# Attention sums copied out of PSUM by ScalarE before VectorE divides them

**Profiler page.** One profiled execution on the slowest core, in us unless ns is written; L12 is line 12 of the kernel. 1 busy time (PEld: TensorE's weight loads), 2 busy tenths in 40 slices (PEclk: granted clock), 3 DMA queues, 4 the chain that ended last, 5 costly groups with the idle time before them and its releaser, 6 DMA issues.

```text
span 932.3 us, 31440 instructions
## 1 busy us (share of the span) xinstructions
PE 885.4 (95%) x14413; PEld 535.0 (57%) x14413; DVE 604.6 (65%) x637; ACT 705.6 (76%) x795; POOL 822.4 (88%) x464
## 2 busy tenths in 40 slices
PE   6787999999999999999999999999999999999984
PEld 3322665666656566666656666666566665666551
DVE  4676767666666766676766667676666666674414
ACT  5677878878777878787787778787887877787853
POOL 6656998999999998999999989999899999999980
PEclk9889999999999999999999999999999999999997
DMA  8000000000000000000000000000000000000000
GB/s 206 1 1 1 2 2 2 2 3 2 2 2 2 2 2 3 2 2 2 2 2 3 2 2 2 3 2 3 2 2 2 2 2 2 26 2 2 2 2 23
DMA packets 8012, 7.86 MB, mean 8 GB/s; under 512 B 1416, under 2 KB 6792, under 8 KB 7880
## 3 DMA queue, kind: packets, MB, share of 16 engines
q1 hardware_dynamic: 7448, 4.67, 2.0%
q10 hardware_dynamic: 432, 1.18, 0.4%
HBM read 5.33 MB, written 0.52 MB: 6 GB/s over the span
## 4 chain that ended last, share of the span: by engine, by line
PE 69%; POOL 17%; DVE 8%; ACT 4%; issue 1%; DMA 1%; DVEq 0%; ACTq 0%; POOLq 0%
PE sc L642 21%; POOL prob_lo L440 17%; PE accs L676 10%; PE mx L518 9%; PE accs L678 8%; PE accs L681 8%; DVE part_max L1098 4%; PE sc L662 4%; PE accs L502 2%; ACT V L867 2%; PE accs L504 1%; PE accs L506 1%; ACT prob L918 1%; DVE V L1089 1%; ACT prob L874 1%
## 5 line engine op out<-in xcount | busy, mean ns | idle before, releaser
L440 POOL TENSOR_TENSOR prob_lo<-prob 128x1024 bf16<-128x1024 f32 (+1 forms) x416 | 763.2, 1865 | 54.7 <-ACT prob L918 52.4
L1098 DVE TENSOR_REDUCE part_max<-mx 128x1 f32<-128x1024 f32 x363 | 443.8, 1223 | 223.3 <-PE mx L518 222.8
L918 ACT ACTIVATE prob<-sc 128x1024 f32<-128x1024 f32 (+1 forms) x416 | 396.9, 1006 | 139.0 <-PE sc L662 139.0
L676 PE MATMUL accs<-V,prob 128*128 128x65 bf16 x3264 | 306.2, 193 | 10.6 <-POOL prob_lo L440 8.4
L678 PE MATMUL accs<-V,prob 128*128 128x64 bf16 x3264 | 304.2, 194 | 0.0
L676 PEld LDWEIGHTS accs<-V,prob 128*128 128x128 bf16 x3264 | 228.0, 98 | 65.9 <-issue 33.6
L642 PE MATMUL sc<-q_hi,K 64*128 64x512 bf16 (+1 forms) x1664 | 245.3, 373 | 0.0
L678 PEld LDWEIGHTS accs<-V,prob 128*128 128x128 bf16 x3264 | 232.3, 97 | 0.0
L681 PE MATMUL accs<-V,prob_lo 128*128 128x65 bf16 x3264 | 231.2, 193 | 0.0
L936 ACT CAST sc<-shift 128x1024 f32<-128x1024 bf16 x192 | 188.4, 981 | 6.1
L642 PE MATMUL sc<-q_lo,K 64*128 64x512 bf16 (+1 forms) x832 | 156.5, 373 | 0.0
(11 more groups left out here) (232 smaller groups left out, 520.3 us busy)
## 6 DMA issues: line engine op xcount, KB each, us to landing
V<-in_ctx_dram ACTq DMA_DIRECT2D x3, 384.0 KB, 6.7
V<-in_ctx_dram SPq DMA_DIRECT2D x3, 384.0 KB, 8.5
V<-in_x_dram SPq DMA_DIRECT2D x2, 256.0 KB, 7.3
K<-in_L_xattn_Wo_dram SPq DMA_DIRECT2D x2, 256.0 KB, 9.5
ctx_lo<-in_x_dram SPq DMA_DIRECT2D x1, 512.0 KB, 4.8
V<-in_L_xattn_Wq_dram SPq DMA_DIRECT2D x1, 256.0 KB, 7.8
out_dram<-xnT_lo SPq DMA_DIRECT2D x1, 256.0 KB, 2.3
out_dram<-V SPq DMA_DIRECT2D x1, 256.0 KB, 2.3
```

Source lines behind the costliest of these rows:

```text
L440: pool.tensor_tensor(prob_lo[:, s, :], prob[:, s, :], prob_hi[:, s, :], ALU.subtract).then_inc(lo_pool, 1)
L676: pe.matmul(acc4[:, qt, :], hi, V[:, off:off + DH + 1], start=t == 0 and qt == 0, stop=False, skip_group_check=True)
L918: act.activation(p, sc[step % 2][:, :, 0:score_columns(step)], ACT.Exp, scale=SCALE).then_inc(p_ready, 1)
L1098: return dve.tensor_reduce(part_max[:, qts[0], piece:piece + 1], b[:, :, :], AX.XY, ALU.max)
```

**Timings so far.**

| what | value |
|---|---|
| median of 3 runs | 931.72 us (931.35 to 935.99) |
| profiled execution: its own time, span | 934.08 us, 932.3 us |
| TensorE matmuls (PE) | 885.4 us busy, 95% |
| GpSimd (POOL) | 822.4 us, 88% |
| ScalarE (ACT) | 705.6 us, 76% |
| VectorE (DVE) | 604.6 us, 65% |
| chain that ended last | PE 69%, POOL 17%, DVE 8%, ACT 4% |
| mean granted clock of TensorE | 0.985 |
| division: reciprocal, multiply (x16) | 172 ns, 425 ns |
| ScalarE copy of 64x256 f32 out of PSUM (L922) | 0.36 us |
| VectorE tensor_scalar: 128x4, 128x512 from SBUF | 0.17 us, 0.48 us |

**Computes.**

```python
def reference(x, ctx_768, ...):
    # q = (x @ Wq), k = (context @ Wk), v = (context @ Wv), 8 heads of 64
    # x is 1 x 1024 x 128, the context 1 x 6404 x 96
    x = x + _L0_xattn_ref(_layernorm(x, axis=-1), ctx_768, ...)
    x = x + _L0_ffn_ref(_layernorm(x, axis=-1), ...)
    return x

def _L0_xattn_ref(x, context, Wq, Wk, Wv, Wo, bo):
    ...
    sim = jnp.einsum('bihd,bjhd->bhij', q, k) * SCALE
    attn = jax.nn.softmax(sim, axis=-1)
    out = jnp.einsum('bhij,bjhd->bihd', attn, v).reshape(B, Nq, H * D)
    return out @ Wo + bo
```

**Change tried.** ScalarE copies the four rows of 65 sums of the group before from PSUM to `o_sum` in SBUF, in block 1 ahead of that block's exponentials. TensorE's first products of the new group wait for that copy instead of for VectorE's multiply. VectorE divides from the copy, with four `tensor_scalar` multiplies of 64 columns each in place of one multiply of 256 columns by a broadcast operand. For the last group nothing is copied: VectorE still divides from PSUM, in the four-part form.

```diff
--- before.py
+++ after.py
@@ -189,6 +189,7 @@
         gateT_lo = sb("gateT_lo", [P, 4, P], BF16)
         uoT = sb("uoT", [P, P], F32)
         o_norm = sb("o_norm", [P, QT, DH], F32)
+        o_sum = sb("o_sum", [P, QT, DH + 1], F32)
         oT = sb("oT", [P, QG], BF16)
         yT = sb("yT", [P, NQ], F32)
         part_max = sb("part_max", [P, QT, PIECES], F32)
@@ -281,6 +282,7 @@
         lo_pool = sem("lo_pool")
         pv_done = sem("pv_done")
         fin_step = sem("fin_step")
+        sums_kept = sem("sums_kept")
         y_rows = sem("y_rows")
         x1_step = sem("x1_step")
         xn2_ready = sem("xn2_ready")
@@ -666,7 +668,7 @@
             def p_times_v(step):
                 g = step // STEPS
                 if step % STEPS == 0 and g > 0:
-                    pe.wait_ge(fin_step, 2 * g)
+                    pe.wait_ge(sums_kept, g)
                 pe.wait_ge(lo_pool, step + 1)
                 for i, n in enumerate(tiles_of(step)):
                     t, at = n % TILES, slots(step).start + i
@@ -700,7 +702,7 @@
 
             def turn_heads(g):
                 pe.wait_ge(bank_free, USE["OT", g])
-                pe.wait_ge(fin_step, (g + 1) * 2)
+                pe.wait_ge(fin_step, (g + 1) * (1 + QT))
                 for k in range(QT // 2):
                     m = pe.transpose(bank[:, k * P:(k + 1) * P],
                                      o_norm[:, 2 * k:2 * k + 2, :].rearrange("p a d -> p (a d)"), ident[:, :])
@@ -807,7 +809,7 @@
             normalised_turned(1, scb[2])
             gate_o_state(0, mxb[1])
             pe.wait_ge(xn2_kept, 4)
-            pe.wait_ge(fin_step, 2 * GROUPS_OF_QUERIES)
+            pe.wait_ge(fin_step, (1 + QT) * GROUPS_OF_QUERIES)
             gate(1, 0, acc[:, :])
             gate(1, 1, spare_bank)
             gate(1, 2, mxb[0])
@@ -917,6 +919,10 @@
                     p = p.rearrange("p a (b q) -> p (a b) q", b=2)
                 act.activation(p, sc[step % 2][:, :, 0:score_columns(step)], ACT.Exp, scale=SCALE).then_inc(p_ready, 1)
 
+            def keep_sums(g):
+                act.wait_ge(pv_done, (g + 1) * STEPS)
+                act.copy(o_sum[:, :, :], acc4).then_inc(sums_kept, 1)
+
             def heads_high(g):
                 act.wait_ge(bank_ready, USE["OT", g] + 1)
                 act.copy(oT4[0:DH, :, 0, :], bank[0:DH, 0:2 * P].rearrange("p (k q) -> p k q", k=2))
@@ -947,6 +953,8 @@
                 g, b = block_n // BLOCKS, block_n % BLOCKS
                 h, half = g // HALVES, g % HALVES
                 final = g == GROUPS_OF_QUERIES - 1
+                if b == DIVIDE_AT and g > 0:
+                    keep_sums(g - 1)
                 exp_step(2 * block_n)
                 exp_step(2 * block_n + 1)
                 if b < BLOCKS - 1:
@@ -1179,12 +1187,17 @@
                     dve.tensor_tensor(y, bank, y, ALU.add).then_inc(bank_free, 1)
 
             def divide(g):
-                dve.wait_ge(pv_done, (g + 1) * STEPS)
-                dve.reciprocal(rden[:, :], acc4[:, :, DH]).then_inc(fin_step, 1)
-                dve.wait_ge(fin_step, g * 2 + 1)
-                dve.tensor_tensor(o_norm[:, :, :], acc4[:, :, 0:DH],
-                                  rden[:, :].rearrange("p (n a) -> p n a", a=1).broadcast_to([P, QT, DH]),
-                                  ALU.mult).then_inc(fin_step, 1)
+                if g < GROUPS_OF_QUERIES - 1:
+                    dve.wait_ge(sums_kept, g + 1)
+                    sums = o_sum
+                else:
+                    dve.wait_ge(pv_done, (g + 1) * STEPS)
+                    sums = acc4
+                dve.reciprocal(rden[:, :], sums[:, :, DH]).then_inc(fin_step, 1)
+                dve.wait_ge(fin_step, g * (1 + QT) + 1)
+                for n in range(QT):
+                    dve.tensor_scalar(o_norm[:, n, :], sums[:, n, 0:DH], rden[:, n:n + 1], None,
+                                      ALU.mult).then_inc(fin_step, 1)
 
             def heads_low(g):
                 dve.wait_ge(bank_hi, HIGH["OT", g])
```

**After the run.** The edit cost 7.7% of the run time.

The changed kernel took 1004.5 us (median of 6 runs, 999.1 to 1007.48) against 933.78 us for the kernel before on the same chips; the ratio is 1.0767, with a 95% interval of 1.0736 to 1.0799. It is slower by about 71 us, where 2.5 us of gain had been forecast. The profiled execution spans 1004.1 us (932.3 before) at a mean granted clock of 0.954 (0.985 before). Two of the ten executions of one experiment, the kernel before with some of GpSimd's subtractions left out, took 1431.95 and 2167.24 us, in a slow state that the other executions do not show, and are left out of its median and its ratio.

What follows compares the result with a forecast made beforehand. TensorE was taken as the bound, GpSimd close behind; 15 x 0.19 = 2.9 us, less a tenth or two for GpSimd and 0.2 us at the end, left about 2.5 us gained: 929.2 us, between 926.0 and 932.2.

Steps and rivals of the forecast that it cites:

- TensorE waits for the division, and the change removes it: Block 1 of each group: TensorE's products with V wait for VectorE's division; true stall about 0.19 us, removed at 15 boundaries.
- ScalarE's copy is free: Block 1: the copy out of PSUM, estimated from one of 0.36 us, fits ScalarE's 0.67 us idle time before the exponentials.
- VectorE's division becomes perhaps 0.2 us longer: Group boundaries: four small multiplies replace one, making VectorE's division perhaps 0.2 us longer altogether.
- The longer division is off TensorE's path: Group boundaries: TensorE needs only the copy, so VectorE's extra 0.2 us or so does not delay it.
- The strongest way to the other side: Late row maximum, its buffer refilled next block, and delayed exponential: 0.3 us at 15 boundaries, about 934 us; slower given 0.07.
- The last division, 0.2 us longer and on the path: End of the last group: the division in four pieces lies on the path and gives back 0.2 us.

**Why the prediction was wrong.**

The main cause: the division's four multiplies now read SBUF and write SBUF, and each of them that met a running GpSimd subtraction had to wait until that was over: three of the four at 14 of the boundaries between groups, all four at the 15th. The four took 4.62 us at each of the 14, and 6.92 us at the 15th, in place of 0.43 us, together 71.6 us of VectorE. At those 14 the row maximum behind them came late, TensorE stood idle for it (49.0 us in all), and behind 13 of these pauses it ran for a while at half its clock. With the same multiplies and GpSimd's subtractions left out around them the kernel took 929.81 us (ratio to the kernel before 0.9963, interval 0.9936 to 0.9990), and each multiply 249 ns; with the same multiplies reading PSUM and no copy it took 937.89 us, and each multiply 276 ns beside a busy GpSimd.

- **TensorE waits for the division, and the change removes it (about 0.19 us each): right.** At the boundary looked at, the first weight load behind the row-maximum matmul came 0.31 us after it in place of 0.52 us. The sum took it 15 times where the record has 14 waits, which changes it by 0.2 us.
- **ScalarE's copy is free (0.36 us estimated, inside 0.67 us of idle time): right.** It took 0.37 us and left 0.36 us of idle time before the exponentials. With copy and early release kept and the division made in one multiply the kernel took 932.15 us (ratio 1.0003, interval 0.9973 to 1.0033).
- **VectorE's division becomes perhaps 0.2 us longer: this is the step that failed.** It grew by 4.2 us (4.62 in place of 0.43). No working was given for the 0.2 us; the durations listed for multiplies by a scalar operand (0.17 and 0.48 us) are those without a GpSimd subtraction beside them. A wait of VectorE for GpSimd was put at nothing, though an input moved from PSUM to SBUF. A GpSimd subtraction takes 1.89 us and they come back to back at a boundary, so a wait ends only at the seam between two of them, and the next multiply finds the next subtraction already running. Splitting the division in four made three such waits out of one, and four in the last group. One multiply of 256 columns with both inputs in SBUF waited once and took 0.99 us.
- **The longer division is off TensorE's path: this failed with it.** The next row maximum stands behind the division in VectorE's order, it has one PSUM buffer, and TensorE runs in order: it could not start the next block's matmuls until that buffer was read. It idled 3.1 or 3.9 us at each of 14 boundaries; its waits on that buffer rose from 1.3 to 50.3 us over the kernel.
- **What the first delay brought with it.** The prediction had no term for the clock. Behind 13 of the 14 pauses the granted clock fell to 0.50, the 1.2 GHz level, and came back some 7 us later at the boundary looked at; behind one of 3.88 us it stayed at 1.00. One minus the mean clock, times the span, gives the time lost to it: (1 - 0.954) x 1004.1 - (1 - 0.985) x 932.3 = 46 - 14 = 32 us. The 13 stretches at 0.50 last 58 us and make 29 us of it; the other 3 us were lost in the first 134 us, before the changed code has run. Waits (+49 us) and clock (+32 us), less about 3 us of won stalls, make 78 us against 72 us in span. Some of the half-speed time fell on idle time (the clock was at 0.50 from 206 on, TensorE started at 206.76), which counts it twice; this reading of the remaining 6 us was not tested.
- **The strongest way to the other side named the right path with about a tenth of its size.** It had a late row maximum holding TensorE at 15 boundaries, for 0.3 us each, which was to end at about 934 us, and a late exponential: the copy delayed none. The row maximum alone held TensorE for up to 3.9 us.
- **The last division, 0.2 us longer and on the path: both wrong, at no cost.** From the reciprocal's start it took 1.07 us (978.17 to 979.24) in place of 0.64 us. But it is not on the path that sets the end: TensorE turns its result only at 980.07 (908.34 before), behind matmuls of the feed-forward part, and the chain goes through those in both kernels.

The trace of the kernel before already held this cost. In its last group VectorE works on other tiles in SBUF beside GpSimd's subtractions, and again when GpSimd has none left:

```profile
873.97 0.75 DVE L1006 TENSOR_SCALAR stat<-stat 128x4 f32<-128x4 f32 x1
874.75 2.34 DVE L1011 TENSOR_TENSOR ctx_lo<-ctx_lo,stat 128x512 f32<-128x512 f32 x1
...
914.04 0.17 DVE L1006 TENSOR_SCALAR stat<-stat 128x4 f32<-128x4 f32 x1
914.24 0.69 DVE L1011 TENSOR_TENSOR ctx_lo<-ctx_lo,stat 128x512 f32<-128x512 f32 x1
...
874.65 4.19 POOL L440 TENSOR_TENSOR prob_lo<-prob 128x1024 bf16<-128x1024 f32 x2
```

The same line and shape takes 0.75 us in place of 0.17 and 2.34 us in place of 0.69, and the short one ends 0.07 us behind the start of the next subtraction (874.72 against 874.65). A median or a best case over all instructions of a line hides such rows.

The Trainium skill describes such waits in SBUF — State Buffer, Who interferes with whom: VectorE and GpSimd share one pair of SBUF ports, a `tensor_scalar` in its two-port mode needs it, and so does an instruction with two SBUF inputs beside a GpSimd instruction that reads SBUF; whoever issues first keeps it for the whole instruction, and the other blocks fully. The traces agree: 1928 ns beside a GpSimd subtraction, 249 ns without one, and 987 ns for the multiply with two SBUF inputs. Its page VectorE: DVE Perf Modes, Why PSUM operands drop a tier, says that an operand in PSUM rules the two-port mode out; the 276 ns out of PSUM beside a busy GpSimd agree. The reciprocal from SBUF, 169 ns beside the busy GpSimd, shows that a single SBUF input alone is not enough to make an instruction wait.

What stays open is whether the early release alone is worth its 2.5 us with GpSimd at full work: with GpSimd at full work every division that read SBUF met one of its subtractions. With one multiply in place of four, TensorE waited 1.8 us in all for late row maxima, which takes back most of it. With the subtractions around the division left out the change was worth 2.4 us by the ratios, but the intervals of the two kernels overlap.

**What to carry to other kernels.**

Before an operand of VectorE moves from PSUM to SBUF, look at what GpSimd runs at that moment: a multiply that costs 0.28 us from PSUM can cost one whole GpSimd instruction (1.9 us) from SBUF, and once for each instruction that it is split into. Take a duration only from rows in which the other engine was as busy as it will be, and look in the trace at hand for rows of one line and shape whose durations differ: here they told of the wait before the change was made. And follow the delayed engine's next instruction too: here it was the reader of a single buffer, which turned VectorE time into TensorE idle time and that, 13 times of 14, into a slower clock.

**What the runs showed of the hardware that was not expected.**

- Waiting went at the grain of whole instructions: at 14 boundaries the four multiplies took 0.76 us, then twice about 1.9 us, then about 0.24 us once GpSimd had run out of work.
- In the last group, where the row maxima no longer hold anything back, GpSimd did not run dry while they ran, and all four multiplies had to wait:

```profile
929.41 6.92 DVE L1199 TENSOR_SCALAR o_norm<-o_sum,rden 128x64 f32<-128x64 f32 x4
...
938.99 19.45 POOL L442 TENSOR_TENSOR prob_lo<-prob 128x1024 bf16<-128x1024 f32 x10 [0.87 <-ACT prob L920]
```

  The chain that ended last goes through these four: behind them GpSimd itself, the engine that sets the pace in this group, ran dry for 0.87 us.

- At a seam one waiting small multiply was let through, ending about 0.1 us behind the start of the next subtraction's record, and it did not make that subtraction longer (1.89 us). Behind the single long multiply it read 2.08 us, and 2.34 us in the kernel before at 876.50, beside the two-input instructions of 512 columns.
- A reciprocal of 128x4 with input and output in SBUF was not held at all: 168 to 178 ns in 15 cases, in each of which a subtraction was running.
